# Readout sums taken once a round over all four quarters in a chunked recurrence kernel on eight cores

**Profiler page.** The page is one execution under the profiler, slowest core; times in us unless marked ns, Lnnn a source line. Parts: engine busy times, 40 slices in busy tenths (PEclk is TensorE's granted clock), DMA queues, the critical chain, the costliest instruction groups (busy, mean ns, idle before and its releaser), DMA issues.

```text
span 1423.3 us, 23462 instructions; the slowest of 8 cores (1415.4 to 1423.3 us)
## 1 busy us (share of the span) xinstructions
PE 1150.8 (81%) x8198; PEld 940.1 (66%) x8198; DVE 1242.4 (87%) x3562; ACT 331.5 (23%) x853; POOL 1054.4 (74%) x1164
## 2 busy tenths in 40 slices
PE   2666768878888988878788988788888988878987
PEld 2443637766676767666676767666776767666875
DVE  3388799999999899999999999999999999998425
ACT  0411120513132211413051212313051313201013
POOL 0258797979888796979798797979797887997000
PEclk9655967989998798989998798989997899879986
DMA  9201010101010010101010110101010101000161
GB/s 295 90 1 31 17 40 16 37 18 39 22 29 25 7 43 12 36 18 39 22 30 24 26 35 6 40 9 39 22 36 18 29 21 29 18 7 4 40 211 35
DMA packets 81430, 53.96 MB, mean 38 GB/s; under 512 B 53408, under 2 KB 78112, under 8 KB 80288
## 3 DMA queue, kind: packets, MB, share of 16 engines
q1 hardware_dynamic: 81312, 52.47, 13.1%
HBM read 41.97 MB, written 10.49 MB: 37 GB/s over the span
## 4 chain that ended last, share of the span: by engine, by line
DVE 48%; PE 22%; POOL 16%; issue 10%; DMA 1%; ACT 1%; SPq 1%; DVEq 0%; POOLq 0%; ACTq 0%
PE ps_a L1551 8%; DVE ring L1527 7%; DVE t_kk L1510 6%; POOL t_dvk L735 5%; PE ps_u L1551 5%; PE ps_f L1551 5%; DVE ring L1520 5%; POOL zr L710 4%; PE ps_h L1551 2%; POOL t_dvk L741 2%; DVE oh_a L1254 2%; POOL zr L706 2%; DVE scores L1182 2%; DVE scores L1177 2%; DVE topi L1134 2%
## 5 line engine op out<-in xcount | busy, mean ns | idle before, releaser
L735 POOL TENSOR_TENSOR t_dvk<-ring,decay 128x384 f32<-128x384 f32 x256 | 304.4, 1189 | 160.4 <-DVE ring L1527 160.4
L1551 PE MATMUL ps_u<-t_kk,cst 128*128 128x384 f32 x512 | 269.3, 612 | 183.3 <-DVE t_kk L1510 182.5
L1551 PEld LDWEIGHTS ps_f<-zr,cst 128*128 128x128 f32 x2048 | 274.3, 213 | 22.7 <-issue 11.3
L1551 PE MATMUL ps_f<-zr,cst 128*128 128x96 f32 x2048 | 275.6, 296 | 0.0
L710 POOL TENSOR_TENSOR zr<-ring,r_t 128x256 f32<-128x256 f32 x256 | 257.1, 1019 | 0.0
L1551 PEld LDWEIGHTS ps_u<-t_kk,cst 128*128 128x128 f32 x512 | 89.0, 217 | 233.4 <-DVE t_kk L1510 228.9
L741 POOL TENSOR_TENSOR t_dvk<-t_dvk,vk 128x128 f32<-128x128 f32 x256 | 168.8, 659 | 24.2
L1510 DVE TENSOR_TENSOR t_kk<-ring,before 128x384 f32<-128x384 f32 x256 | 178.7, 698 | 3.7
L1520 DVE TENSOR_TENSOR ring<-ps_u,behind 128x384 f32<-128x384 f32 x256 | 139.6, 545 | 37.7 <-PE ps_u L1551 35.7
L1527 DVE TENSOR_TENSOR ring<-ring,t_dvk 128x384 f32<-128x384 f32 x256 | 161.4, 630 | 5.3 <-POOL t_dvk L741 3.1
L706 POOL TENSOR_TENSOR zr<-ring,k_fin 128x64 f32<-128x64 f32 (+1 forms) x192 | 138.8, 738 | 0.7 <-DVE ring L1527 0.7
(11 more groups left out here) (263 smaller groups left out, 1745.0 us busy)
## 6 DMA issues: line engine op xcount, KB each, us to landing
vk<-v_scratch SPq DMA_DIRECT2D x128, 128.0 KB
x_in<-in_x SPq DMA_DIRECT2D x16, 256.0 KB, 2.8
wdown<-in_down SPq DMA_DIRECT2D x1, 4096.0 KB, 26.0
wup<-in_up SPq DMA_DIRECT2D x1, 4096.0 KB, 37.4
zr<-kept SPq DMA_DIRECT2D x3, 1024.0 KB, 10.1
cst<-in_params SPq DMA_DIRECT2D x1, 2651.5 KB, 12.1
kept_v<-xxx SPq DMA_DIRECT2D x16, 128.0 KB, 1.9
kept<-yr SPq DMA_DIRECT2D x32, 64.0 KB, 2.0
```

The costliest lines, as they stand in the source:

```text
L735: gp.tensor_tensor(v(t_dvk, 0, *STATE), state_after(j - 1), of_step(decay[turn.par], j), ALU.mult).then_inc(s_pd, 1)
L1551: return te.matmul(o, lhs, rhs, start=first, stop=last)
```

**Old kernel.**

| What | Value |
|---|---|
| Median of 3 runs | 1428.14 us |
| Span of the profiled execution, its slowest core | 1423.3 us (cores: 1415.4 to 1423.3) |
| Busy: PE, PEld, DVE | 1150.8, 940.1, 1242.4 us |
| Busy: ACT, POOL | 331.5, 1054.4 us |
| DVE busy from 100 to 1300 us | 1140.37 of 1200 us |
| Matmuls from `zr` into `ps_f`, 128x96, 2048 records | 275.6 us busy |
| DVE idle ahead of the product from `ps_u` (L1520), put down to PE | 35.7 us |
| Chain that ended last | DVE 48%, PE 22%, POOL 16%, issue 10% |

**Reference program.**

```python
def step(S, inp):
    r_, w_, k_, v_, kk_, b_ = inp
    sab = jnp.einsum('bhvk,bhk->bhv', S, kk_)
    S = S * jnp.exp(w_)[:, :, None, :] + sab[..., None] * b_[:, :, None, :] + v_[..., None] * k_[:, :, None, :]
    y = jnp.einsum('bhvk,bhk->bhv', S, r_)
    return (S, y)
S0 = jnp.zeros((B, H, N, N), x.dtype)
_, y = jax.lax.scan(step, S0, (rh, wh, kh, vh, kkh, bh))
...
x = x + s * silu(experts(xn))
```

**Modification.**

`readout` takes the 32 rows of a round once, 192 columns wide, where it took 64 of 96 columns (two quarters at a time). They run in steps 2 to 5 of the next round (8, 12, 4 and 8 rows), and for the last round in steps 2 and 3. The products of quarter 0 overwrite `zr`, so they now wait for the whole readout of the round before, and move from steps 5 and 6 to steps 6 and 7.

```diff
-Y_AT = ({14: (0, 12), 15: (0, 8), 16: (0, 4), 18: (0, 8), 19: (1, 6), 21: (1, 12), 23: (1, 14)},
-        {16: (0, 10), 17: (0, 8), 18: (0, 6), 19: (0, 8), 21: (1, 14), 23: (1, 18)},
-        {19: (0, 16), 20: (0, 16), 21: (1, 16), 22: (1, 16)})
+Y_AT = {18: 8, 19: 12, 20: 4, 21: 8}
+LAST_Y_AT = {18: 16, 19: 16}
...
-            return Y_AT[2 if r == rounds - 1 else r % 2]
+            return LAST_Y_AT if r == rounds - 1 else Y_AT
...
-            Z_AT = {5: (0, (0, 1, 2)), 6: (0, (3, 4, 5)), 8: (1, (0, 1)), 9: (1, (2, 3)), 10: (1, (4, 5)),
+            Z_AT = {6: (0, (0, 1, 2)), 7: (0, (3, 4, 5)), 8: (1, (0, 1)), 9: (1, (2, 3)), 10: (1, (4, 5)),
                     13: (2, (0, 1, 2)), 14: (2, (3, 4, 5))}
...
-                            if sixths[0] == 0 and q % 2 == 0:
-                                need(pool, s_y, 2 * (r - 1) + q // 2 + 1)
+                            if sixths[0] == 0 and q == 0:
+                                need(pool, s_y, r)
...
-                        act.wait_ge(s_y, 2 * r)
+                        act.wait_ge(s_y, r)
...
-            def readout(r, pair, rows):
-
-
-                if pair == 0 and rows[0] == 0:
+            def readout(r, rows):
+
+                if rows[0] == 0:
                     need(pe, s_yr, r)
                 for i_ in rows:
                     m, row = divmod(i_, N)
                     if row == 0:
-                        pe.wait_ge(s_z[m], QUARTERS * r + 2 * pair + 2)
-                    i = mm(v(ps_f, m * KINDS * OT + pair * 2 * SS, (OT, KINDS), (1, 2 * SS)),
-                           c_("spread", N - 1 - row, (1, P)),
-                           v(zr, m * ZH + row * OT + pair * 2 * SS, (ZK, KINDS), (1, 2 * SS)), row == 0, row == N - 1)
+                        pe.wait_ge(s_z[m], QUARTERS * (r + 1))
+                    i = mm(v(ps_f, m * KINDS * OT, (1, KINDS * OT)), c_("spread", N - 1 - row, (1, P)),
+                           v(zr, m * ZH + row * OT, (ZK, KINDS), (1, OT)), row == 0, row == N - 1)
                 if rows[-1] == HALVES * N - 1:
                     i.then_inc(s_y, 1)
```

More of the change, by code:

```diff
@@ L1748, in rows_at @@
             def rows_at(r, at):
-                pair, count = readout_at(r)[at]
-                done = sum(c for k, (p, c) in readout_at(r).items() if p == pair and k < at)
-                return pair, range(done, done + count)
+                done = sum(c for k, c in readout_at(r).items() if k < at)
+                return range(done, done + readout_at(r)[at])
             def products_by_token():
@@ L1861, in _ @@
                         if s in range(rounds) and j + J * (r - s) in readout_at(s):
-                            readout(s, *rows_at(s, j + J * (r - s)))
+                            readout(s, rows_at(s, j + J * (r - s)))
                     if turn.project:
```

**Forecast.** Bound by VectorE's chain of steps where the change acts; 16 x (2 + 1 - 1) = 32 us, less about 3 at the end and some 7 regained: 22 us slower, 1450 us, range 1420 to 1475.

**Effect.** Change in run time: +2.4%.

The changed kernel took 1462.08 us (median of 4 runs, 1459.84 to 1463.85), beside 1426.91 us for the kernel before (now the median of 4 runs): a ratio of 1.0244, 95% interval 1.0225 to 1.0263. It is slower by 35 us. In some executions of any of these kernels one die shows a lower granted clock and the whole takes longer; ratios leave those executions out.

What follows compares the result with a forecast made beforehand.

Steps and rivals of the forecast that it cites:

- the wait for GpSimd in step 7: Step 7's state write waits for quarter 0's later products: up to 3.3 us, about 2 us a round in the sum.
- step 3: TensorE has 24 records in this step, 4.1 us instead of 1.56, so the projections start 1 us a round later.
- the steps that lost their readouts: Steps 7, 14, 15 and 0 lose their readouts, worth perhaps 1 us a round gained.
- The end: At the end, where TensorE has no step to wait for: 2 to 4 us gained, about 3 in the sum.
- Idle time that would take up the loss: Later idle time regains some 7 us of the loss.

**Why the prediction was right, and what it had not seen.**

**The outcome.** The prediction was slower, 1450 us in a range of 1420 to 1475; the time was 1462.1 us, a loss of 35 us where 22 were forecast. The direction and the main mechanism, the wait for GpSimd in step 7, were right. Other terms missed, and partly against each other, so that the total came as near as it did is in part luck. Per round, step 7 grew by 2.4 us (2 in the sum); steps 3 to 5 together shrank by 0.35 (1 more was forecast for step 3); the steps that lost their readouts grew by 0.1 (1 less was forecast); step 9 grew by 0.45 (it had no term). The end became 1.6 us longer, where about 3 less was forecast.

**The main cause.** The kernel became slower above all because VectorE now waits in step 7 of each round for GpSimd's products of quarter 0. The ring holds eight states, so VectorE may write the state of step 7 only when GpSimd has made the products of quarter 0. The change moved the second half of these into step 7, where they stand behind that step's t_dvk. VectorE's wait for them rose from 1.5 to 33.0 us on the slowest core, and step 7 from 5.02 to 7.41 us. Moving only these products in the kernel before, the readout untouched, took 1458.0 us beside 1429.0: 29 of the 35 us. The prediction named this wait, gave it up to 3.3 us in the round that it read, an odd one, and put 2 us a round into the sum. As idle time put down to GpSimd it was 2.9 us in odd rounds, and 1.8 us as the mean; the step grew by 2.4 us.

**What hides behind it.** With the products put back into steps 5 and 6 and all else as changed, the kernel still took 1455.4 us. In even rounds of that run TensorE idled 1.9 us before step 6's sum over keys (0.2 us in the kernel before), the granted clock fell to 0.54, and the projections behind took 5.8 us instead of 3.3 and held up the same write of step 7. In the changed kernel itself the gap was 1.3 us, the clock 0.70 and the projections took 4.8 us. With only the products moved and the old readout, the gap was 0.1 us, so it comes with the new readout. Filling the gap with eight unused matmuls brought the kernel with early products to 1440.6 us; filling it with the products still late brought nothing (1462.0 us). The two causes sit side by side ahead of one write, so removing either alone shows 0 to 7 us, and both together 21.5 us. The prediction had no term for the clock. The page of the Trainium skill "TensorE: Matmul & The Clock Gate", section "Loop structure matters more than you think", says that the loop nest decides whether matmuls stay at the full clock. The trace agrees: with eight matmuls added in the gap, the clock behind it was 1.00 instead of 0.54, and the kernel 15 us faster.

**The readout in step 3.** The prediction had the 24 wider records of step 3 delay the projections by about 1 us a round. Step 3 grew by 0.72 us, all of it in even rounds (4.32 to 5.84 us); in odd rounds, one of which the prediction had read, it went from 5.50 to 5.53. But step 5 shrank by 1.11 us. The clock in steps 3 to 5 rose from between 0.72 and 0.78 to between 0.95 and 1.00, and the first group of projections took 3.3 us instead of 5.4. A smaller part of step 5's gain belongs to the products that left it: moved alone in the kernel before, they took it from 5.62 to 5.20 us, and moved back in the changed kernel, from 4.51 to 4.68. So the term was wrong in sign for steps 3 to 5 together: they gained 0.35 us a round.

**Steps 7, 14, 15 and 0 without their readouts.** They were to give 1 us a round. They gave nothing: steps 14 and 0 are unchanged within 0.03 us, step 15 grew by 0.14, and step 7 grew by its wait. What TensorE saved did not shorten a step; behind it stand lower clocks (0.97 to 0.81 in step 15, 0.96 to 0.70 in step 0, 0.99 to 0.50 in step 8, 0.78 to 0.56 in step 9). Step 9 grew by 0.45 us. With TensorE kept busy in steps 0, 7, 14 and 15 by unused matmuls, step 9 took 5.22 us and step 3 5.24 instead of 5.63 and 5.68, and the kernel 1453.6 us: the low clock in these steps costs some 8 us, net of what the added matmuls cost themselves (steps 7 and 8 grew by 0.15 and 0.19 us).

**The end.** It was to give 2 to 4 us. From the last state on, the kernel took 117.3 us instead of 115.7, the mean of the cores. A record of 192 columns took 0.168 us (0.17 was estimated), and the last sums were copied 4.8 us earlier, yet the stage of TensorE that follows the experts' matmuls (into `ps_a`) started 3.9 us later. The timelines show where that arises. In the kernel after, the first half of the readout, 5.4 us, stands ahead of 32 of the experts' matmuls into `ps_h`, so the first of the small matmuls into `ps_s` that follow starts 23.8 us after the last state instead of 18.6. In the kernel before, the readout stood only between these small matmuls, where TensorE otherwise waits for VectorE (2.34 us before each of several of them in the kernel after). From the first of them to the next group from `wup`, it took 20.8 us after and 20.3 before. The kernel after, then the one before:

```profile
1354.38 5.37 PE L1550 MATMUL ps_f<-zr,cst 128*128 128x192 f32 x32
1359.58 3.73 PE L1550 MATMUL ps_h<-xh,wdown 128*128 128x128 f32 x32
1364.82 0.95 PE L1550 MATMUL ps_s<-oh,oh_a 80*128 80x32 f16 x32 [1.50 <-DVE gh L1271]
1365.62 7.13 PE L1550 MATMUL ps_f<-zr,cst 128*128 128x192 f32 x32
...
1375.88 0.97 PE L1550 MATMUL ps_s<-oh,oh_a 80*128 80x32 f16 x32 [2.34 <-DVE gh L1271]
1379.19 1.01 PE L1550 MATMUL ps_s<-oh,oh_a 80*128 80x32 f16 x32 [2.34 <-DVE gh L1271]
...
1385.60 11.16 PE L1550 MATMUL ps_h<-wup,gh 128*128 128x256 f32 x40 [0.78 <-DVE gh L1271]
```

```profile
1312.04 9.18 PE L1551 MATMUL ps_h<-xh,wdown 128*128 128x128 f32 x80
1322.71 0.95 PE L1551 MATMUL ps_s<-oh,oh_a 80*128 80x32 f16 x32 [1.50 <-DVE gh L1272]
1323.52 3.79 PE L1551 MATMUL ps_f<-zr,cst 128*128 128x96 f32 x32
...
1342.98 10.59 PE L1551 MATMUL ps_h<-wup,gh 128*128 128x256 f32 x40 [0.78 <-DVE gh L1272]
```

The 1.6 us themselves are no firm loss: with only the products moved and the end as in the kernel before, it took 118.6 us. What is shown is that the forecast gain did not come.

**Idle time that would take up the loss.** The prediction let 7 us be regained in later idle time. The products moved alone lost 29 us, 1.8 us a round, though step 7 grew by 2.2: about 0.4 us a round was regained, 6 us, in step 5 above all. In that kernel this term was of the right size; in the changed one it cannot be told from what the clock did to step 5.

**What stays open.** With the products early and the gap filled, 12 us remain over the kernel before. By step they lie in step 3 (+0.76 us a round), step 9 (+0.43), step 6 (+0.34), step 15 (+0.27) and step 7 (+0.26), less step 5 (-0.98) and step 11 (-0.18). The runs with added matmuls tie part of steps 3 and 9 to the clock; the rest was not taken apart.

**What to carry to other kernels.**

Before work of an off-path engine is moved by one step, look for who waits for its end: here 76 us less of TensorE's matmuls gained nothing, while some 3 us a round of GpSimd's work, one step later, cost 29 us. Where two engines can each hold up one write, undo both before concluding: either alone looked like almost no cause in the changed kernel. Taking work from TensorE left a gap here behind which the rest ran at a lower granted clock, so read the granted clock step by step and not only its mean.

**What the runs showed of the hardware that was not expected.**

A gap of 1.9 us in TensorE's work, in a stretch that was otherwise dense, was followed by a granted clock of 0.54 (near 1.2 GHz) for the group of projections behind it; with the gap filled, the clock there was 1.00 (2.4 GHz) in the same rounds. The group took 5.77 and 3.28 us. The length of the gap alone did not set the clock: behind a mean gap of 1.30 us it was 0.70 in the changed kernel, and 0.55 in the changed kernel with unused matmuls added in steps 0, 7, 14 and 15. The low stretches did not only shrink or grow with the work, they moved: the first group of projections ran at 5.4 us in the kernel before and at 3.3 us in the changed one, with the same instructions. On TensorE's side, 1024 records of 192 columns were busy for 199.3 us where 2048 of 96 columns had been for 275.6, since halving the columns did not halve the time of a record (0.118 us for 96 columns and 0.168 us for 192, back to back at the end of the two kernels).
